# Routing weights applied on VectorE after the down projection, first-layer maxima scaled on ScalarE, and a new order on all engines

## What was changed

VectorE no longer weighs the activations. Each down projection goes to its own place in PSUM, and VectorE adds it to the tokens with the routing weight as a scalar for each partition (`add_output`, two operations per unit). `spread_weights`, the selector, the split of the routing weights and the zeroed rows are gone; the down biases become one product per half, added by `add_biases`. ScalarE does `scale_max`. Since nothing has to be zeroed, the down bias and the down weights are loaded right behind the router's rows. The lists of all engines have a new order.

```diff
-        def scale_max(dve, t):
+        def scale_max(act, t):
...
-            dve.scalar_tensor_tensor(neg_scaled[:, t, :], neg_max[:, i, :], first_rstd[:, t:t + 1], zeros[:, 0:HEADS], ALU.mult, ALU.add).then_inc(max_scaled, 1)
+            act.activation(neg_scaled[:, t, :], neg_max[:, i, :], ACT.Copy, scale=first_rstd[:, t:t + 1]).then_inc(max_scaled, 1)
...
         def set_down_bias(dve):
-            dve.wait_ge(route_loaded, 64)
-            dve.scalar_tensor_tensor(bias_alpha[:], w_down_bias[:], ALPHA, zeros[:, 0:D], ALU.mult, ALU.add).then_inc(down_bias_ready, 1)
-            dve.wait_ge(down_bias_ready, 1)
-            dve.tensor_tensor(bias_hi[:], bias_alpha[:], zeros[:, 0:D], ALU.add).then_inc(down_bias_ready, 1)
-            dve.wait_ge(down_bias_ready, 2)
-            dve.tensor_tensor(bias_lo[:], bias_alpha[:], bias_hi[:], ALU.subtract).then_inc(down_bias_ready, 1)
+            dve.wait_ge(route_loaded, 48)
+            dve.tensor_scalar(bias_alpha[:], w_down_bias[:], ALPHA, None, ALU.mult).then_inc(down_bias_ready, 1)
...
+        OUT_BANKS = [score_banks[1][0], score_banks[1][1], o_bank, d_bank]
+        out_of = lambda u: (GU_BANKS[u % 2], 0) if u == UNITS - 2 else (OUT_BANKS[u // 2 % 4], u % 2)
...
+        def sum_biases(pe, g):
             pe.wait_ge(w_copied, g + 1)
...
             for j in range(HALF_TILES):
                 tokens = slice(j * P, (j + 1) * P)
-                pe.matmul(SUM_BANKS[g][:, tokens], w_tok_t[g][:, tokens], bias_hi[:], start=(j == 0), stop=False)
-                pe.matmul(SUM_BANKS[g][:, tokens], w_tok_t[g][:, tokens], bias_lo[:], start=False, stop=False)
+                mm = pe.matmul(MOE_BANKS[g][:, tokens], w_rows[g][:, tokens], bias_alpha[:], start=True, stop=True)
+            mm.then_inc(biases_summed, 1)
...
-        def weigh_unit(dve, u):
-
-            k, n = u % SLOTS, u // 2
-            dve.wait_ge(silu_done, u + 1)
-            dve.wait_ge(w_spread, n + 1)
-            dve.scalar_tensor_tensor(silu[:, k], silu[:, k], SILU_LIMIT, SPREAD_BANKS[n % 2][:, (u % 2) * HT:(u % 2 + 1) * HT],
-                                     ALU.min, ALU.mult).then_inc(weighed, 1)
-
         def act_unit(dve, u):
...
-            dve.tensor_tensor(act_e[k][:], silu[:, k], up_one[k][:], ALU.mult).then_inc(act_ready, 1)
+            dve.scalar_tensor_tensor(act_e[k][:], silu[:, k], SILU_LIMIT, up_one[k][:], ALU.min, ALU.mult).then_inc(act_ready, 1)
 
         def down_unit(pe, u):
...
-                mm = pe.matmul(SUM_BANKS[g][:, tokens], act_e[k][:, tokens], w_down[:, e, :], start=False, stop=last and j == HALF_TILES - 1)
+                at = place * HT + j * D
+                mm = pe.matmul(bank[:, at:at + D], act_e[k][:, j * P:(j + 1) * P], w_down[:, e, :], start=True, stop=True)
             mm.then_inc(down_done, 1)
 
-        def finish_half(dve, g):
-            dve.wait_ge(down_done, EXPERTS * (g + 1))
+        def add_output(dve, u):
+            g, e = divmod(u, EXPERTS)
+            bank, place = out_of(u)
+            dve.wait_ge(down_done, u + 1 if u >= UNITS - 2 else u // 2 * 2 + 2)
+            if e == 0:
+                dve.wait_ge(chain[g], LINKS)
+            for j in range(HALF_TILES):
+                t, at = g * HALF_TILES + j, place * HT + j * D
+                if e:
+                    dve.wait_ge(summed[g], HALF_TILES * BIAS_AT + 1 if e == BIAS_AT else sum_step(e - 1, j) + 1)
+                dve.scalar_tensor_tensor(x_all[:, t, :], bank[:, at:at + D], w_tok[g][:, j, e:e + 1], x_all[:, t, :], ALU.mult, ALU.add).then_inc(summed[g], 1)
...
                 sp.dma_start(router_rows[:], row_router.partition_broadcast(P)).then_inc(route_loaded, 16)
-                sp.wait_ge(rows_zeroed, 1)
-                sp.dma_start(w_down_bias[0:EXPERTS, :], down_bias).then_inc(route_loaded, 16)
-                sp.dma_start(w_down_bias[EXPERTS:2 * EXPERTS, :], down_bias).then_inc(route_loaded, 16)
+                sp.dma_start(w_down_bias[:], down_bias).then_inc(route_loaded, 16)
                 sp.dma_start(w_down[:], down).then_inc(down_loaded, 16)
...
                 gate_up_unit(pe, 15)
-                down_unit(pe, 8)
-                down_unit(pe, 9)
                 down_unit(pe, 10)
                 down_unit(pe, 11)
                 down_unit(pe, 12)
+                sum_biases(pe, 1)
                 down_unit(pe, 13)
                 down_unit(pe, 14)
                 down_unit(pe, 15)
...
+                set_biases(dve)
+                measure_first(dve, 0)
+                mask_key_bias(dve)
                 build_first_keys(dve)
-                measure_first(dve, 0)
+                build_more_keys(dve)
                 set_more_constants(dve)
-                mask_key_bias(dve)
-                build_more_keys(dve)
                 find_max(dve, 0, 0)
                 find_max(dve, 0, 1)
-                scale_max(dve, 0)
-                measure_first(dve, 1)
+                set_down_bias(dve)
                 shift(dve, 0, 0)
                 shift(dve, 0, 1)
+                measure_first(dve, 1)
                 find_max(dve, 1, 0)
                 find_max(dve, 1, 1)
...
                 shift(dve, 7, 0)
                 shift(dve, 7, 1)
-                set_down_bias(dve)
                 rank_logits(dve, 0)
...
                 act_unit(dve, 15)
-                finish_half(dve, 0)
-                finish_half(dve, 1)
+                add_biases(dve, 1)
+                add_output(dve, 12)
+                add_output(dve, 13)
+                add_output(dve, 14)
+                add_output(dve, 15)
```

More of the change, by code:

```diff
@@ L57 @@
 FIRST_SQUARES = 3
-COL_SELECT, COL_COLUMNS = HALF, HALF + EXPERTS
+COL_COLUMNS = HALF
 COL_FIRST_KEYS = COL_COLUMNS + COLS
@@ L166, in build @@
         w_tok = [sb(f"w_tok{g}", [P, HALF_TILES, EXPERTS]) for g in range(HALVES)]
-        w_split = [sb(f"w_split{g}", [P, HALF_TILES, 2, EXPERTS]) for g in range(HALVES)]
-        w_tok_t = [sb(f"w_tok_t{g}", [P, HT], F32R) for g in range(HALVES)]
+        w_rows = [sb(f"w_rows{g}", [EXPERTS, HT]) for g in range(HALVES)]
         silu = sb("silu", [P, SLOTS, HT])
@@ L670, in build @@
         chain = [sem(f"chain{g}") for g in range(HALVES)]
-        powered, w_turned, w_copied, w_spread, w_biased = (sem(n) for n in ("powered", "w_turned", "w_copied", "w_spread", "w_biased"))
+        powered, w_turned, w_copied, biases_summed = (sem(n) for n in ("powered", "w_turned", "w_copied", "biases_summed"))
         gu_ready, gate_copied, silu_done, up_copied = (sem(n) for n in ("gu_ready", "gate_copied", "silu_done", "up_copied"))
-        clipped, weighed, act_ready = sem("clipped"), sem("weighed"), sem("act_ready")
-        down_done, summed, finished = sem("down_done"), sem("summed"), sem("finished")
+        clipped, act_ready = sem("clipped"), sem("act_ready")
+        down_done = sem("down_done")
+        summed = [sem(f"summed{g}") for g in range(HALVES)]
         MOE_BANKS = [e_bank, score_banks[0][1]]
         GU_BANKS = [c_bank, score_banks[0][0]]
-        SPREAD_BANKS = score_banks[1]
-        SUM_BANKS = [o_bank, d_bank]
+        OUT_BANKS = [score_banks[1][0], score_banks[1][1], o_bank, d_bank]
+        out_of = lambda u: (GU_BANKS[u % 2], 0) if u == UNITS - 2 else (OUT_BANKS[u // 2 % 4], u % 2)
         COL_LOGITS = HT
-        LINKS = 11
+        LINKS = 10
+        BIAS_AT = EXPERTS // 2
+        SUM_STEPS = HALF_TILES * EXPERTS + 1
+        sum_step = lambda e, j: HALF_TILES * e + j + (e >= BIAS_AT)
         def measure_moe(dve, t):
@@ L772, in weigh_experts @@
             dve.scalar_tensor_tensor(w_tok[g][:], chosen[g][:], 1.0 / ALPHA, by_expert(row_stat[g][:, 2, :]), ALU.mult, ALU.mult).then_inc(chain[g], 1)
[L773 to L776, removed]
         def turn_weights(pe, g):
-            pe.wait_ge(chain[g], LINKS + 1)
+            pe.wait_ge(chain[g], LINKS)
             for j in range(HALF_TILES):
-                mm = pe.transpose(MOE_BANKS[g][0:2 * EXPERTS, j * P:(j + 1) * P], w_split[g][:, j].rearrange("p s e -> p (s e)"), ident[:])
+                mm = pe.transpose(MOE_BANKS[g][0:EXPERTS, j * P:(j + 1) * P], w_tok[g][:, j, :], ident[:])
             mm.then_inc(w_turned, 1)
@@ L786, in copy_weights @@
             act.wait_ge(w_turned, g + 1)
[L787 to L805, removed]
+            act.copy(w_rows[g][:], MOE_BANKS[g][0:EXPERTS, 0:HT]).then_inc(w_copied, 1)
+        def sum_biases(pe, g):
             pe.wait_ge(w_copied, g + 1)
             if g == 0:
[L809 to L812, removed]
+                pe.wait_ge(down_bias_ready, 1)
             for j in range(HALF_TILES):
                 tokens = slice(j * P, (j + 1) * P)
-                pe.matmul(SUM_BANKS[g][:, tokens], w_tok_t[g][:, tokens], bias_hi[:], start=(j == 0), stop=False)
-                pe.matmul(SUM_BANKS[g][:, tokens], w_tok_t[g][:, tokens], bias_lo[:], start=False, stop=False)
```

(191 more changed lines are left out.)

127 lines of the change are left out of this document (48 added, 79 removed).

## The computation

```python
x = x + L0_xattn(layernorm(x), ctx)     # 16 heads of 8, 64 keys per sequence
x = x + L0_ffn(layernorm(x))            # sigmoid(xr @ Wr.T) * (relu(xk @ Wk.T)**2 @ Wv.T), token shift
x = x + L1_xattn(layernorm(x), ctx)     # the same attention with biases and an output projection
x = x + L1_ffn(layernorm(x))

def L1_ffn(flat):                       # 8 experts, top 2, computed densely
    scores = softmax(flat @ router_weight.T + router_bias)
    topk_vals, topk_idx = top_k(scores, 2)
    w = zeros((T, E)).at[arange(T)[:, None], topk_idx].set(topk_vals)
    gu = einsum('th,ehf->tef', flat, gate_up_proj) + gate_up_bias
    gate, up = minimum(gu[..., :I], 7.0), clip(gu[..., I:], -7.0, 7.0)
    act = (up + 1.0) * gate * sigmoid(gate * 1.702)
    down = einsum('tei,eih->teh', act, down_proj) + down_bias
    return einsum('teh,te->th', down, w)
```

## Where the time went without the edit

| what | value |
|---|---|
| time, median of 3 runs | 78.34 us (78.33 to 78.69) |
| the profiled execution's own time | 78.79 us |
| its span on the slowest core, and on all cores | 76.9 us, 76.2 to 76.9 us |
| TensorE matmul busy | 68.3 us, 89% |
| VectorE busy | 59.8 us, 78% |
| ScalarE busy | 52.0 us, 68% |
| GpSimd busy | 43.2 us, 56% |
| granted TensorE clock | 1.0 on every core |
| `weigh_unit` on VectorE (L878), 16 times | 6.0 us, 414 ns each |
| `act_unit` on VectorE (L888), 16 times | 6.5 us, 445 ns each |
| `scale_max` on VectorE (L516), 4 times | 1.8 us; three took about 0.23 us, one 1.06 us |
| one 128x128 addition from PSUM on VectorE (L601) | 0.29 us |
| VectorE busy from 10 to 20 us | 9.68 us of 10 |
| TensorE busy from 55 to 70 us | 15.0 us of 15 |

### One profiled run, no edit

How to read it: one execution, slowest core, us unless ns; L and a number is a source line. 1 busy time by engine, 2 the same in 40 slices (tenths; PEclk the granted TensorE clock), 3 DMA queues, 4 the chain that set the end, 5 groups by cost and what they waited for, 6 DMA issues and landing times.

```text
span 76.9 us, 2554 instructions; the slowest of 8 cores (76.2 to 76.9 us)
## 1 busy us (share of the span) xinstructions
PE 68.3 (89%) x964; PEld 55.3 (72%) x964; DVE 59.8 (78%) x191; ACT 52.0 (68%) x138; POOL 43.2 (56%) x96
## 2 busy tenths in 40 slices
PE   3999999998978798979899776998999999999960
PEld 3779594737556694546794426888999999999950
DVE  3809699999999758799978899886394596698940
ACT  3311138899999998685868647899979568748200
POOL 7500304997984187895718979105674798434300
PEclk9999999999999999999999999999999999999999
DMA  1858619500000000160000000000000000000011
GB/s 7 233 179 227 184 49 334 191 18 0 9 4 0 0 13 0 32 243 2 13 0 0 9 0 0 0 9 0 0 0 4 9 0 0 0 0 0 9 68 68
DMA packets 2204, 3.67 MB, mean 48 GB/s; under 512 B 512, under 2 KB 1680, under 8 KB 2064
## 3 DMA queue, kind: packets, MB, share of 16 engines
q1 hardware_dynamic: 2048, 3.31, 14.0%
q10 hardware_dynamic: 144, 0.20, 0.7%
HBM read 3.25 MB, written 0.26 MB: 46 GB/s over the span
## 4 chain that ended last, share of the span: by engine, by line
PE 54%; DVE 17%; ACT 16%; issue 5%; POOL 5%; ACTq 0%; POOLq 0%
PE score_bank L478 5%; PE o_bank L898 5%; PE d_bank L898 5%; DVE neg_max L509 4%; PE score_bank L501 4%; PE score_bank L535 4%; DVE shifted L526 3%; ACT probs_t L543 3%; PE score_bank L801 2%; ACT k_second L375 2%; PE score_bank L837 2%; PE score_bank L839 2%; PE c_bank L837 2%; PE score_bank L838 2%; PE c_bank L839 2%
## 5 line engine op out<-in xcount | busy, mean ns | idle before, releaser
L871 POOL TENSOR_SCALAR up_one<-up_one 128x256 f32<-128x256 f32 x16 | 6.6, 415 | 9.0 <-ACT up_one L859 4.5
L509 DVE TENSOR_REDUCE neg_max<-score_bank 128x8 f32<-128x512 f32 x16 | 10.3, 681 | 0.5 <-PE score_bank L501 0.5
L535 PE MATMUL score_bank<-near_sb,shifted 128*128 128x128 f32 x64 | 9.3, 276 | 0.4 <-DVE shifted L526 0.4
L543 ACT ACTIVATE probs_t<-score_bank 128x512 f32<-128x512 f32 x16 | 9.0, 600 | 0.9 <-PE score_bank L535 0.8
L535 PEld LDWEIGHTS score_bank<-near_sb,shifted 128*128 128x128 f32 x64 | 7.2, 141 | 3.1 <-DVE shifted L526 3.1
L878 DVE SCALAR_TENSOR_TENSOR silu<-silu,score_bank 128x256 f32<-128x256 f32 x16 | 6.0, 414 | 0.9 <-PE score_bank L801 0.9
L561 PEld LDWEIGHTS o_bank<-v_bd,probs_t 128*32 128x32 f32 x512 | 5.1, 110 | 2.1 <-ACT probs_t L543 1.4
L888 DVE TENSOR_TENSOR act_e<-silu,up_one 128x256 f32<-128x256 f32 x16 | 6.5, 445 | 0.0
L375 ACT ACTIVATE k_second<-d_bank,masked_bk,keys_sb 128x512 f32<-128x512 f32 x8 | 5.9, 782 | 0.1
L561 PE MATMUL o_bank<-v_bd,probs_t 128*32 128x18 f32 x512 | 5.9, 187 | 0.0
L314 POOL TENSOR_TENSOR gu_lo<-w_gate_up,gu_hi 128x256 fp32r<-128x256 f32 x8 | 5.7, 727 | 0.0
(11 more groups left out here) (217 smaller groups left out, 210.7 us busy)
## 6 DMA issues: line engine op xcount, KB each, us to landing
w_gate_up<-in_gate_up SPq DMA_DIRECT2D x1, 1024.0 KB, 11.8
w_down<-in_down SPq DMA_DIRECT2D x1, 512.0 KB, 4.4
w_sq<-in_squares SPq DMA_DIRECT2D x1, 448.0 KB, 7.1
far_sb<-in_far SPq DMA_DIRECT2D x1, 256.0 KB, 6.4
out<-x_sb SPq DMA_DIRECT2D x2, 128.0 KB, 1.7
early_sb<-in_early ACTq DMA_DIRECT2D x1, 192.0 KB, 3.5
near_sb<-in_near SPq DMA_DIRECT2D x1, 192.0 KB, 3.4
x_sb<-in_x_in SPq DMA_DIRECT2D x1, 192.0 KB, 6.2
```

The costliest lines, as they stand in the source:

```text
L509: dve.tensor_reduce(neg_max[:, i, s * HALF:(s + 1) * HALF], by_score(score_banks[i % 2][s][:]), AX.X, ALU.max, negate=True).then_inc(max_d ...
L535: mm = pe.transpose(score_banks[i % 2][s][:, n * P:(n + 1) * P], shifted[i % 2][:, s, n * P:(n + 1) * P], ident[:])
L543: act.activation(probs_t[i % 2][:, s * PAIRS:(s + 1) * PAIRS, :], score_banks[i % 2][s][:].rearrange("p (n t) -> p n t", t=P), ACT.Exp, sc ...
L871: pool.tensor_scalar(up_one[k][:], up_one[k][:], LIMIT + 1.0, 1.0 - LIMIT, ALU.min, ALU.max).then_inc(clipped, 1)
```

## A guess before measuring

The prediction took the expert layer as bound by TensorE and VectorE as nearly always busy in the attention stages: 78.3 - 1.2 - 1.2 + 5.2 + 0.3 = 81.4 us, range 79.3 to 83.2 us.

## Measured

The edit cost 8.3% of the run time.

The changed kernel takes 85.2 us (84.6 to 85.65, 4 runs) against 78.52 us before (78.33 to 78.82, 4 runs): ratio 1.0833, 95% interval 1.0805 to 1.0862. It is slower by about 6.7 us. The profiled execution took 85.19 us; its slowest core spans 83.4 us. Medians are over all runs of a kernel, and ratios leave out runs in a slower state of the chip, so the two can differ a little.

What follows compares the result with a forecast made beforehand.

Steps and rivals of the forecast that it cites:

- The late first shift: VectorE's first shift, behind the wait for the down bias, begins near 16.9 us instead of 11.7 us: 5.2 us late.
- The clock: TensorE idles for some 4 us during VectorE's wait; 0.3 us allowed should its granted clock fall.
- The gain of the attention stages: Scaling on ScalarE, fewer bias operations and the new order save about 1.2 us where VectorE is nearly always busy.
- The gain of the expert layer: In the expert layer, sixteen spreading matmuls leave TensorE, worth 1.9 us; after tail and VectorE additions, 1.2 us gained.

## Review

### Why the prediction had the direction and the cause right, and missed the size

The main cause of the slowdown is one wait. VectorE's list has the scaling of the down bias ahead of the first shift, and the bias lies in the load queue behind 1 MB of gate and up weights. VectorE stood idle for 6.2 us on the slowest core. With that scaling alone moved back to its late place the kernel took 78.37 us, 0.9951 of before instead of 1.0833; the kernel before with a like wait put in, and nothing else, took 85.01 us. The wait also made TensorE's granted clock fall, which cost 1.1 to 1.7 us more on the cores where it fell.

I predicted 81.4 us, 79.3 to 83.2 us; 85.2 us was measured. By steps:

- **The late first shift: right, a little small.** The first shift is VectorE's first subtraction of row maxima, which now stood behind the wait. I put it 5.2 us late, from the landing of the gate and up weights at 16.3 us. On core 3, the slowest, it became 5.66 us (11.45 to 17.11 us). The Trainium skill's page "DMA: Bandwidth & Descriptors", section "Queues, rings and completion order", says that each DMA engine takes the descriptors of a ring in order and that a semaphore's increment lands only after the earlier writes of that engine. The trace agrees: the bias landed at 16.95 us, 0.5 us behind the weights issued before it. With the router's loads and the bias issued ahead of those weights the shift began at 12.6 to 14.1 us on the eight cores instead of 14.2 to 17.6 us.
- **The clock: mis-sized, 0.3 us for 1.1 to 1.7 us.** I had seen that TensorE would idle for some 4 us, and priced a fall of its clock at a token. The granted clock was 0.50, the lower of its two levels (1.2 of 2.4 GHz), from about 16.9 to 23.7 us on core 3, and from 17.9 us on TensorE was busy without a break, while VectorE and ScalarE waited for it in part. The way from the first shift to the expert layer took 41.11 us at the fallen clock and 39.44 us on the one core that kept it. With extra matmuls filling most of the wait a core with nearly as late a shift kept its clock and took 39.43 us. The Trainium skill's page "TensorE: Matmul & The Clock Gate", section "Part 1: The HAM clock gate (the "warmup" mystery)", names these two rates of the clock gate, the lower one for an idle engine. The trace agrees, with 0.50 and 1.00 in the stretches and values between them only where the clock changes.
- **The gain of the attention stages: this step failed.** I credited 1.2 us for scaling the maxima on ScalarE, fewer bias operations and the new order, "where VectorE is nearly always busy". Together they were worth nothing. On the core whose clock stayed at 1.00 it took 39.44 us from the first shift to the first `silu` on ScalarE, where the expert layer begins; on all cores before it took 39.31 to 39.37 us. With the scaling of the down bias alone put back to its late place, so that there was no wait, the expert layer began 0.45 us later than before on core 3, and 0.3 us later in the median of the cores. VectorE's work did set the pace at first: up to 17.6 us the chain of waits of the kernel before runs through it, with two of the four scalings in it, 0.23 and 1.06 us. But ScalarE, which got them, had no room: from 14 to 26 us it was busy for 11.65 of 12 us on core 3, and from 18.3 to 24.9 us the chain runs through it (lines below). Moving the scaling of the maxima onto ScalarE in the kernel before, and nothing else, took VectorE out of that stretch of the chain, started ScalarE's building of keys 0.39 us later and made the kernel 0.3 us slower (ratio 1.0041). In the changed kernel with the bias scaled late, moving it back off ScalarE made no difference (0.9954 and 0.9951 of before).

  ScalarE's share is in the stretch from 14 to 26 us of the kernel before (core 3; us, PE, PEld, DVE, ACT, POOL busy, granted clock, DMA share, GB/s), followed by its chain of waits (core 1, its slowest; start us, us, what), in part:

```profile
14.00:26.00 12.00, 10.17 (x249) 6.78 (x248) 11.37 (x31) 11.65 (x26) 9.08 (x19) 1.00 0.06 17
```

```profile
11.12 0.23 DVE neg_scaled L516
...
14.30 1.06 DVE neg_scaled L516
...
17.62 0.67 PE score_bank L535 x4
...
18.80 0.77 ACT k_second L375
...
21.10 0.49 ACT xf L208
...
22.60 1.11 ACT probs_t L543 x2
23.70 0.67 ACT k_second L375
24.38 0.17 ACT relu_k L649
```

- **The gain of the expert layer: right in kind, 0.7 to 0.95 us for 1.2 us.** From the first `silu` to the end core 3 takes 25.18 us, and 24.96 us with the bias scaled late, against 25.91 us before. The 1.9 us of spreading matmuls did leave TensorE. But the additions on VectorE, 9.0 us for 6.0 us of weighing, pile up at the end. There the chain of waits, which was TensorE's down projections before, is made of VectorE's additions.

The chain of waits after the change, from 76 us on (start us, us, what), against 3.58 us of down projections and one addition of 0.42 us before:

```profile
76.85 0.41 DVE act_e L841
77.26 0.32 DVE x_sb L876 x2
...
78.55 0.43 DVE x_sb L882
79.07 0.41 DVE x_sb L876 x2
...
80.11 0.40 DVE x_sb L876 x2
...
80.63 0.34 DVE x_sb L876
```

The terms as measured on core 3 are 5.66 + 1.77 - 0.73 = 6.7 us, which is the whole difference. In the prediction they were 5.2, then 0.3 less 1.2, then -1.2: 3.1 us. Of the 3.6 us between the two sums, 1.3 us are the gain of the attention stages that was not there and 1.4 us the clock. The range reached only to 83.2 us because it took that gain for sure, without asking whether ScalarE could take the work, and the clock for nearly free.

What is not settled: which of the moves in the lists costs the 0.45 us at the start of the expert layer without the wait. With the bias scaled late, ScalarE's placing of the first values waits for TensorE and starts at 11.58 us instead of 10.90 us on core 3, and the first exponentials start at 13.49 us instead of 13.16 us, although the first shift is 0.6 us earlier. During the wait that work was hidden, but no run moved it by itself.

### What to carry to other kernels

A small operation put early in an engine's list brings its longest wait with it, and everything behind it stands still: look up when its data land, on the slowest core and in the order of the load queue, before giving it a place that only looks free. Add to such a stop the price of a fallen TensorE clock, and read it from stretches at either level. Credit a gain for work moved from one engine to another only where the chain of waits runs through the first and the second has room. Here 1.3 us of the moved work stood in the chain, but the engine that got it was busy for 11.65 of 12 us from there on, and nothing was gained.

### What the runs showed of the hardware

The length of TensorE's pause did not by itself say whether the clock would fall. After the change one core was idle for 2.37 us and kept 1.00, and one idle for 2.97 us fell to 0.50; with extra matmuls of zeros ahead of the pause, two cores idle for 1.99 and 1.76 us fell, and one idle for 1.22 us did not. These are rows of single executions, and no run varied the pause alone. So the same late load can cost one core a microsecond more than another: 78.8 and 79.8 us with the first shift at 14.2 us on both.

The landing of one load in one execution spread over the cores by 3.4 us (first shift at 14.21 to 17.63 us). On the four cores with the latest shift SyncE took 3.08 to 3.73 us to issue the router's rows, which stand behind the weights in its list, and on the other four 0.64 to 0.81 us. No run shows which of the two brings the other. Core 3:

```profile
5.61 3.73 SPq L897 DMA_DIRECT2D router_rows<-in_row_router  x1
9.37 1.13 SPq L898 DMA_DIRECT2D w_down_bias<-in_down_bias  x1
```

The slowest core sets the time, so a wait for a load is priced by the latest landing.
